# Graph attention with layer norm: counts looked up by a one-hot matmul, listed rows finished beside the last group

## The diff under test

The neighbour counts of the listed rows are no longer stored to a table and gathered. A one-hot of each row's place in its block of 128 is made and turned by TensorE (`mark_home`, `turn_home`, `take_home`), and one matmul with it picks a row of all counts, of which VectorE keeps the right block. `edge_lookup` runs after bank 1 of chunk 4 of the last group, and `edge_parts` after bank 0 of chunk 5 (before: after bank 0 of chunk 7).

A listed row that lies in groups 0 to 6 takes its sum from `g_table`, which has 3,584 rows now, and is finished and scattered in `edge_parts`. For a listed row of the last group, its own part and its weight are scattered into a table of that group's 512 rows (`row_table`, 513 columns), and the last group is then mixed from this table, straight out of PSUM. The last group is finished in two halves, the last bank's rows by VectorE and sent by SyncE. The base matmuls of `edge_bases` stand after chunk 2 of group 3 (before: chunk 1). The gathers of x for the first tile are issued earlier.

```diff
+        def mark_home(dve, a):
+            nc.vector.tensor_scalar(home_i[:, 0:1], edge_sb[:, bass.ds(a, 1), 0], P - 1, None, ALU.bitwise_and)
+            nc.vector.tensor_scalar(home_i[:, 1:2], edge_sb[:, bass.ds(a, 1), 0], P.bit_length() - 1, None,
+                                    ALU.logical_shift_right)
+            dve.drain()
+            nc.vector.tensor_copy(home[:], home_i[:])
+            dve.drain()
+            nc.vector.tensor_scalar(block_mark, lane[:, 0:NT], home[:, 1:2], None, ALU.is_equal)
+            nc.vector.tensor_scalar(hot, lane[:], home[:, 0:1], None, ALU.is_equal).then_inc(hot_made, 1)
+
+        def take_home(dve, a):
+            dve.wait_ge(hot_turned, a + 1)
+            nc.vector.tensor_copy(look, ps_b[:, 2 * P:3 * P]).then_inc(look_made, 1)
+
         def edge_weights(dve, tiles):
             with dve.Fori(0, tiles) as a:
-                dve.wait_ge(nd_in, 16 * a + 16)
+                dve.wait_ge(looked, a + 1)
+                nc.vector.tensor_tensor(block_nd, ps_b[:, 3 * P:3 * P + 2 * NT].rearrange("p (n c) -> p n c", c=2),
+                                        block_mark.unsqueeze(2).to_broadcast([P, NT, 2]), ALU.mult)
+                dve.drain()
+                nc.vector.tensor_reduce(nd[:], block_nd.rearrange("p n c -> p c n"), AX.X, ALU.add)
...
                 nc.vector.scalar_tensor_tensor(one(w_own, a), w_tmp[:, 1:2], 1.0, w_tmp[:, 0:1], ALU.add,
-                                               ALU.subtract).then_inc(nd_used, 1)
+                                               ALU.subtract)
+                mark_home(dve, a + 1)
+                take_home(dve, a + 1)
...
+            def turn_home(a):
+                pe.wait_ge(hot_made, a + 1)
+                nc.tensor.transpose(ps_b[:, 2 * P:3 * P], hot, ident[:]).then_inc(hot_turned, 1)
+
+            def edge_lookup():
+                pe.wait_ge(coef_made, GR)
+                with pe.Fori(0, tiles) as a:
+                    pe.wait_ge(look_made, a + 1)
+                    nc.tensor.matmul(ps_b[:, 3 * P:3 * P + 2 * NT], look, nd_row[:].rearrange("p n c -> p (n c)"),
+                                     start=True, stop=True).then_inc(looked, 1)
+                    turn_home(a + 1)
...
-            multiply_group(pe, SLOT_GROUP, between={1: edge_bases})
+            multiply_group(pe, SLOT_GROUP, between={2: edge_bases})
...
-            multiply_group(pe, GR - 1, between={CH // 2: lambda: spread_sources(0, src_field, src_spread)},
-                           between_banks={0: edge_parts}, count_at=CH // 2)
+            multiply_group(pe, GR - 1, between={2: lambda: turn_home(0), 3: lambda: spread_sources(0, src_field, src_spread)},
+                           between_banks={(CH // 2, 1): edge_lookup, (CH // 2 + 1, 0): edge_parts}, count_at=CH // 2)
...
+            g, half, last = GR - 1, KB // 2, KB - 1
+            mix_last_rows(dve, 0, half)
+            join_stats(dve, g, 0, half, g)
+            mix_last_rows(dve, half, last)
+            scale_rows(dve, g, 0, half, g)
+            mix_last_rows(dve, last, KB)
+            join_stats(dve, g, half, KB, g + 1)
+            scale_rows(dve, g, half, KB, g + 1)
+            dve.wait_ge(shift_made, g + 2)
+            nc.vector.tensor_scalar(y_row[:, last], y_row[:, last], rstd[:, last:KB], shift[:, last:KB], ALU.mult,
+                                    ALU.add).then_inc(last_made, 1)
...
+            nc.scalar.activation(x_row[:, :, H], w_off[:, (GR - 1) * KB:GR * KB], ACT.Copy).then_inc(xpart_made, 1)
+            act.wait_ge(xpart_made, KB * GR + 1)
+            act.dma_start(late_rows, x_row[:]).then_inc(base_sent, 16)
...
+                act.wait_ge(late_sent, 16 * a + 16)
+            for k in range(KB):
+                act.dma_start(x_row[:, k], late_rows[:, k]).then_inc(late_in[k], 16)
```

More of the change, by code:

```diff
@@ L41, in edge_columns, with build @@
     return n
-def build(nc, x, adj_t, adj_diag, pairs, wq_t, bq, wk_t, bk, out, g_table, nd_table, part_table):
+def build(nc, x, adj_t, adj_diag, pairs, wq_t, bq, wk_t, bk, out, g_table, row_table):
     N, H = x.shape
@@ L87, in build @@
         neighbours = sb("neighbours", [P, WIDE * KB], F32)
-        x_row = sb("x_row", [P, KB, H], F32)
+        x_row = sb("x_row", [P, KB, H + 1], F32)
         g_row = sb("g_row", [P, KB, H], F32)
@@ L104, in build @@
         pair_sb = sb("pair_sb", [EP, ET, 2], I32)
-        adj_index = sb("adj_index", [EP, ET], I32)
-        digits_i = sb("digits_i", [EP, ET, 4], I32)
-        index_part = digits_i[:].rearrange("p t f -> p (t f)")[:, 0:3 * ET].rearrange("p (i t) -> p i t", t=ET)
+        adj_index_space = sb("adj_index_space", [P, ET], I32)
+        adj_index = adj_index_space[0:EP]
+        digits_space = sb("digits_space", [P, ET, 4], I32)
+        digits_i = digits_space[0:EP]
+        index_part = digits_i.rearrange("p t f -> p (t f)")[:, 0:3 * ET].rearrange("p (i t) -> p i t", t=ET)
         digits = sb("digits", [EP, ET, 4], BF16)
-        lane_i = sb("lane_i", [EP, P], I32)
-        lane = sb("lane", [EP, P], BF16)
+        lane_i = sb("lane_i", [P, P], I32)
+        lane = sb("lane", [P, P], BF16)
         end_digits = sb("end_digits", [P, 4], F32)
         p_field = sb("p_field", [P, HEADS + 1], F32)
-        adj_val = sb("adj_val", [EP, ET], F32)
+        adj_val_space = sb("adj_val_space", [P, ET], F32)
+        adj_val = adj_val_space[0:EP]
         off_diag = sb("off_diag", [EP, ET], F32)
@@ L116, in build @@
         unit = sb("unit", [EP, ET], F32)
-        live_sum = sb("live_sum", [EP, ET], F32)
+        live_sum_space = sb("live_sum_space", [P, ET], F32)
+        live_sum = live_sum_space[0:EP]
         live_total = sb("live_total", [EP, 1], BF16)
@@ L121, in build @@
         base_total = sb("base_total", [P, 2], F32)
-        place = sb("place", [EP, ET], F32)
+        place_space = sb("place_space", [P, ET], F32)
+        place = place_space[0:EP]
         slot_f = sb("slot_f", [EP, ET], F32)
@@ L148, in build @@
         out_slot = sb("out_slot", [P, ET], I32)
+        late, rep_late = live_sum_space, place_space
+        late_slot = adj_index_space
+        table_row = digits_space[:].rearrange("p t f -> p (t f)")[:, 0:ET + 1]
         ident = sb("ident", [P, P], F32)
@@ L157, in build @@
         row_index = sb("row_index", [P, 1], I32)
+        late_index = sb("late_index", [P, 1], I32)
+        g_ends = sb("g_ends", [P, 1], I32)
         tile_top = sb("tile_top", [P, HEADS + 1], F32)
@@ L160, in build @@
         nd = sb("nd", [P, 2], F32)
+        home_i = sb("home_i", [P, 2], I32)
+        home = sb("home", [P, 2], F32)
         n_free = sb("n_free", [P, 1], F32)
@@ L177, in build @@
         bq_sb, bk_sb = fix, fix_sum
-        fix_part, fix_y = q_sb, k_sb
+        fix_y = k_sb
+        fix_part = x_space[:, 0, 2:4].rearrange("p t h -> p (t h)")[:, 0:H + 1]
         chosen = x_space[:].rearrange("p b t h -> p (b t h)")[0:EP, 0:ET * P // 2].bitcast(BF16).rearrange("p (c j) -> p c j", j=P)
@@ L185, in build @@
         same, younger, apart, pair_out = (pair_space[:, (HEADS + i) * P:(HEADS + i + 1) * P] for i in (4, 5, 6, 7))
+        hot, look = younger, apart
+        block_mark, block_nd = same[:, 0:NT], same[:, NT:3 * NT].rearrange("p (n c) -> p n c", c=2)
         g_src, fix_out = x_space[:, 3, 0], x_space[:, 3, 1]
@@ L260, in build @@
         exp_made = sem("exp_made")
-        nd_sent = sem("nd_sent")
-        nd_in = sem("nd_in")
-        nd_used = sem("nd_used")
+        hot_made = sem("hot_made")
+        hot_turned = sem("hot_turned")
+        look_made = sem("look_made")
+        looked = sem("looked")
+        last_made = sem("last_made")
+        late_ready = sem("late_ready")
+        row_ready = sem("row_ready")
         src_field = sem("src_field")
@@ L276, in build @@
         parts_done = sem("parts_done")
-        part_sent = sem("part_sent")
-        part_in = sem("part_in")
+        late_sent = sem("late_sent")
+        base_sent = sem("base_sent")
+        late_in = [sem(f"late_in{k}") for k in range(KB)]
         x_tiles = x.rearrange("(c t p) h -> c p t h", p=P, t=TC)
@@ L314, in load_rows @@
                     sp.wait_ge(y_made, KB * g)
-                sp.dma_start(x_row[:], x_rows[g]).then_inc(xrow_in, 16)
+                sp.dma_start(x_row[:, :, 0:H], x_rows[g]).then_inc(xrow_in, 16)
             for t in range(TC):
@@ L348, in _ @@
                         load_rows(g)
+            sp.wait_ge(last_made, 1)
+            sp.dma_start(out_rows[GR - 1, :, KB - 1:KB], y_row[:, KB - 1:KB]).then_inc(out_sent, 16)
+            sp.wait_ge(out_sent, 16 * (GR + 2))
         @block.gpsimd
@@ L367, in _ @@
             pool.sem_inc(att_made, 1)
-            pool.sem_inc(nd_used, 1)
-            pool.sem_inc(pair_room, 1)
             pool.wait_ge(index_made, 1)
@@ L400, in _ @@
                 pool.drain()
-            pool.wait_ge(nd_sent, 16 * GR)
+            pool.wait_ge(exp_in, 1)
```

(90 more changed lines are left out.)

20 lines of the change are left out of this document (8 added, 12 removed).

## The computation

```python
# x: (4096, 512) f32; adj: (4096, 4096) of 0 and 1 with a full diagonal, about 2 further ones in a row
# rel_pair_index: (10000, 2), both ends below 1500
def ref(x, adj, pairs, Wq, bq, Wk, bk):
    sub, obj = pairs[:, 0], pairs[:, 1]
    q = (x[sub] @ Wq.T + bq).reshape(-1, 8, 64)
    k = (x[obj] @ Wk.T + bk).reshape(-1, 8, 64)
    att = ((q * k).sum(-1) / np.sqrt(64)).T
    scores = jnp.zeros((8, 4096, 4096)).at[:, sub, obj].set(att)
    scores = jnp.where((1.0 - adj).astype(bool)[None], -jnp.inf, scores)
    scores = scores.at[:, di, di].set(1e-07)
    attn = jax.nn.softmax(scores, axis=2)
    return (attn.sum(axis=0) / 8) @ x

out = layernorm(x + ref(x, adj, ...))
```

## Baseline

| | before |
|---|---|
| median of 3 runs | 485.57 us (485.43 to 486.58) |
| profiled execution | 485.96 us |
| its span | 484.4 us |
| TensorE matmul busy | 462.8 us (96%) |
| VectorE busy | 305.1 us (63%) |
| ScalarE busy | 246.7 us (51%) |
| GpSimd busy | 132.2 us (27%) |

### Its profile

The page is one execution under the profiler, slowest core; times in us unless marked ns, Lnnn a source line. Parts: engine busy times, 40 slices in busy tenths (PEclk is TensorE's granted clock), DMA queues, the critical chain, the costliest instruction groups (busy, mean ns, idle before and its releaser), DMA issues.

```text
span 484.4 us, 6192 instructions
## 1 busy us (share of the span) xinstructions
PE 462.8 (96%) x2230; PEld 212.4 (44%) x2230; DVE 305.1 (63%) x532; ACT 246.7 (51%) x393; POOL 132.2 (27%) x111
## 2 busy tenths in 40 slices
PE   8999999999999998999999999999999999999960
PEld 3344444444444443444544444444544444444420
DVE  6899999934939545729497148703586814871363
ACT  2454777634694652923249337732267733684031
POOL 1003888888888873000020000000000000001121
PEclk9999999999999999999999999999999999999995
DMA  8969999553794964942259957921357743730133
GB/s 273 341 238 413 354 362 338 187 198 89 240 367 134 387 182 153 365 177 87 88 177 406 406 202 255 365 100 53 121 112 281 288 189 116 257 149 2 43 127 115
DMA packets 36193, 105.81 MB, mean 218 GB/s; under 512 B 8962, under 2 KB 9087, under 8 KB 28226
## 3 DMA queue, kind: packets, MB, share of 16 engines
q1 hardware_dynamic: 20194, 86.61, 49.3%
q10 hardware_dynamic: 12736, 16.81, 9.6%
q0 software_dynamic: 3232, 1.98, 2.8%
HBM read 88.22 MB, written 17.33 MB: 218 GB/s over the span
## 4 chain that ended last, share of the span: by engine, by line
PE 53%; POOL 24%; issue 7%; DMA 7%; DVE 5%; SPq 1%; ACT 1%; DVEq 0%; POOLq 0%
PE ps_g L1197 25%; PE ps_g L1198 25%; POOL adj_val L376 24%; DMA adj_raw<-adj_t 4%; PE ps_a L1238 1%; DVE x_lo L566 1%; DMA x_space<-g_table,ends 1%; SPq L320 1%; DVE ind L534 1%; DMA adj_val<-adj_t,adj_index 1%; DVE y_row L490 1%; DMA part_table<-x_space 1%; ACT sel L998 1%; DVE count L551 0%; DVE count L904 0%
## 5 line engine op out<-in xcount | busy, mean ns | idle before, releaser
L1197 PE MATMUL ps_g<-x_hi,sel 128*128 128x512 f16 x768 | 291.2, 379 | 0.6 <-ACT sel L998 0.6
L1198 PE MATMUL ps_g<-x_lo,sel 128*128 128x512 f16 x768 | 291.1, 379 | 0.0
L998 ACT ACTIVATE sel<-ind,down 128x512 bf16<-128x512 bf16 x246 | 155.1, 708 | 102.4 <-DVE ind L534 76.3
L376 POOL DMA_INDIRECT adj_val<-adj_t,adj_index x80 | 119.1, 1489 | 64.4 <-DVE adj_index L600 40.3
L1197 PEld LDWEIGHTS ps_g<-x_hi,sel 128*128 128x128 bf16 x768 | 75.2, 98 | 90.4 <-ACT sel L998 1.0
L1198 PEld LDWEIGHTS ps_g<-x_lo,sel 128*128 128x128 bf16 x768 | 75.1, 98 | 89.5 <-issue 0.7
L534 DVE TENSOR_SCALAR ind<-adj_raw 128x2048 bf16<-128x2048 f32 x62 | 77.4, 1250 | 16.9 <-ACT sel L998 8.9
L551 DVE TENSOR_TENSOR count<-count,ind 128x2048 bf16<-128x2048 bf16 x50 | 61.2, 1225 | 1.6
L406 POOL COPY ends<-edge_sb 128x2 int32 x1 | 0.2, 184 | 193.4 <-DMA nd_table<-nd_row 193.4
L977 ACT ACTIVATE x_hi<-x_space,up 128x512 f16<-128x512 f32 x32 | 20.8, 712 | 39.4 <-DVE up L584 39.4
L1036 ACT ACTIVATE g_row<-ps_g 128x512 f32<-128x512 f32 x28 | 16.0, 591 | 46.6 <-PE ps_g L1198 46.3
(11 more groups left out here) (230 smaller groups left out, 296.5 us busy)
## 6 DMA issues: line engine op xcount, KB each, us to landing
adj_raw<-adj_t SPq DMA_DIRECT2D x62, 1024.0 KB, 6.8
x_row<-x SPq DMA_DIRECT2D x8, 1024.0 KB, 5.8
x_space<-x SPq DMA_DIRECT2D x7, 1024.0 KB, 14.4
g_table<-g_row ACTq DMA_DIRECT2D x7, 1024.0 KB, 5.9
out<-y_row ACTq DMA_DIRECT2D x7, 1024.0 KB, 10.1
adj_raw<-adj_t SPq DMA_DIRECT2D x8, 256.0 KB, 5.7
adj_val<-adj_t,adj_index POOLq DMA_INDIRECT x80, 5.2
x_space<-x SPq DMA_DIRECT2D x4, 256.0 KB, 5.0
```

Of the source, the lines that this page charges most:

```text
L376: pool.indirect_dma_start(out=adj_val[:, c:c + 1], out_offset=None, in_=adj_flat, in_offset=bass.IndirectOffsetOnAxis(ap=adj_index[:, c:c ...
L998: nc.scalar.activation(sel[:, s % SEL_BUFS, t], ind[:, s % IND_BUFS, t], ACT.Copy, scale=down[:, n:n + 1]).then_inc(sel_made, 1)
L1197: nc.tensor.matmul(ps_g[k][:], w, x_hi[:, n], start=(n == 0), stop=False)
L1198: last = nc.tensor.matmul(ps_g[k][:], w, x_lo[:, n], start=False, stop=(n == NT - 1))
```

## On the chip

The edit saved 0.99% of the run time.

| | before | after |
|---|---|---|
| median | 485.50 us (485.09 to 486.58, 4 runs) | 481.66 us (481.07 to 482.00, 4 runs) |
| profiled execution | 485.96 us | 481.96 us |
| its span | 484.4 us | 480.2 us |
| last product of TensorE ends | 467.86 us | 473.32 us |
| from there to the end of the span | 16.5 us | 6.9 us |

The changed kernel takes 0.9901 of the time before (95% interval 0.9874 to 0.9929): 3.8 us faster by the medians, 4.2 us by the spans of the two profiled executions.

The account below looks back on a forecast made before the run. TensorE was taken to bound the kernel up to 467.86 us, then idle 16.5 us. Terms: -9.2 - 1.5 + 5.2 + 1.7 = -3.8 us, giving 481.8 us, 8 chances in 10 for 478.8 to 484.2 us.

Parts of the forecast that it names:

- The tail: After TensorE's last product: 16.5 us of idleness shrinks to 4.0 + 2.9 + 0.4 = 7.3 us, a gain of 9.2 us.
- TensorE's wait of 1.5 us at the base matmul: At the base matmul, now one chunk (6.9 us) later: the wait goes, a gain of 1.5 us.
- The new wait: Inside the lookup: TensorE stands 4.8 us for the next tile's one-hot, plus 0.4 us of new matmuls, once.
- The granted clock: After the stand in the lookup: falls to 1.2 GHz, costing 1.7 us, within 0 to 3.5 us.
- The parts matmul's operand ready in time: At the parts matmul, 5.2 us after the lookup's stand: it should find its operand ready.
- The way to a slower kernel: Rest of the last group: clock stays low for 20 us and more, costs over 10 us, about 489 us; slower: 0.06.

## Looking back

### Why the prediction was right

The forecast was 481.8 us, from 3.8 us less time; 481.66 us was measured, against 485.5 us before. The main cause is that the finish of the listed rows moved out from behind the last product. The kernel before stood 16.5 us after TensorE's last product; now 6.9 us are left, 9.7 us less. That this needs their early finish was shown by putting only their parts matmul (the product that sums their listed neighbours) back to bank 0 of the last chunk, with all the rest as changed: 492.26 us, 10.6 us slower than the changed kernel and slower than the kernel before, because the patched table then landed after the last product, four mixes had to wait for it, and 17.6 us were left. What the early place would bring without the new tables was not measured.

Term by term, in the order of the forecast:

- The tail. Forecast: 7.3 us left of 16.5, by the old steps for the last bank without the waits between them, plus its landing. Measured: 6.9 us (0.3 us to the last bank's mix, 3.7 us to the last send, 2.5 us for its landing, 0.3 us behind it). Right.
- TensorE's wait of 1.5 us at the base matmul in group 3, removed by placing that matmul one chunk later. The count matmul of the last group starts 1.3 us earlier. Right by the trace, within what starts differ by, but not shown by the times. With the base matmuls put back alone the kernel took 482.43 us, 0.8 us more, an interval that overlaps; the wait there was 0.7 us. Its size depends on the run, 0.7 to 1.5 us.
- The new wait. Forecast: TensorE stands 4.8 us for the one-hot of a next tile that VectorE makes only after the weights, and has 0.4 us of new matmuls. Measured: a wait of 4.2 us, and 4.8 us in all from the lookup to the next product. The sum of the two forecasts (5.2 us) was 0.4 us too large. This was on the path in full: with the one-hot made before the lookup instead, the kernel took 475.94 us, 5.7 us less, and TensorE waited 0.8 us in all there.
- The granted clock. Forecast: it falls in that wait as it had in the old tail, and costs 1.7 us, a middle for which no row stood. Measured: it went from 1.00 to 0.50 some 2 us into the standing and was back at 1.00 about 4.7 us after TensorE went on; 24 products took 7.3 us instead of 5.2 us. So 2.2 us, mis-sized by 0.5 us. With 16 unread products filling the standing the clock stayed at 1.00 and the kernel took 479.09 us, 2.6 us less, 2.3 us of it from the count matmul to TensorE's last product; the term is a real one. Its size is not fixed: the same wait cost 1.7 us and 2.8 us in two other kernels that have it, so how near the forecast came here is luck. The Trainium skill, "TensorE: Matmul & The Clock Gate", section "What's actually happening", has the clock at half rate after idleness and at full rate after activity. Both directions are in this trace.
- The parts matmul's operand ready in time: yes, at 448.93 us, and TensorE came to it at 453.3 us.

By these terms the forecast was too slow by 0.5 us for the tail and 0.4 us for the wait, and too fast by 0.2 us for the base matmul and 0.5 us for the clock; it had no term for the matmuls that spread the sources, which now stand ahead of the count and gave 0.2 us. What is left is 0.4 us, by which the profiled spans differ (4.2 us) from the forecast (3.8 us). That the medians meet it to 0.1 us is luck; the mechanism and the range are not. The way to a slower kernel that the forecast named, a clock that stays low for the rest of the group, did not happen.

What the forecast did not see is what the lookup is good for. I held afterwards that counts gathered through a table would do better than the lookup, as in the kernel before. Alone, that took 484.54 us: the gather of 128 counts took 8.1 us because the 1,026 KB store of the last group's rows was issued 2.4 us before it. With the store held back until the counts had landed, the gather took 3.1 us and the kernel 478.55 us. So the lookup keeps the counts clear of that store, and it is not the only way to be faster than the 481.66 us of the lookup as written; but with its wait mended the lookup took 475.94 us and is the better one, since with a table the last bank was mixed 2.0 us later after its product and its tail was 10.6 us instead of 6.9 us. Left open is why stores of the same size at the end took 2.1 to 2.5 us to land in some of these kernels and 3.7 to 5.6 us in others. The slow ones all ran beside gathers for a tile that this input does not have, the quick ones did not; no run took these gathers out.

### What to carry to other kernels

Look first at what runs after the last product: patching of few rows can be done beside the last group, if what it patches is ready in time. Where it stands can decide all: the same new code took 481.66 us with the patching early and 492.26 us with it late. In a loop over tiles that runs once, look at what the producer waits for on behalf of the next pass: here TensorE waited 4.2 us for a tile that does not exist, and paid 2.2 us more in clock. GpSimd's gathers for that tile are worth the same look. Before a small gather on the path, see which large transfer is issued just ahead of it, and hold that one back if it has time.

### What the runs showed of the hardware

- In a wait of 4.2 us the granted clock fell to 0.50 (1.2 GHz) 2.1 us after TensorE's last product, and stayed there 4.7 us into steady products, so that the wait cost 6.4 us. In two other kernels with the same wait it fell after 3.3 and 4.4 us, and the wait cost 7.0 and 5.9 us. With waits of 0.7 and 0.8 us it stayed at 1.00. With the counts by a table it stayed at 1.00 through a wait of 3.5 us and fell in one of 1.4 us that followed after two short matmuls.
- A gather of 128 pairs of counts (1 KB) took 8.1 us from issue to landing beside a store of 1,026 KB issued 2.4 us earlier, and 3.1 us without it.
- 16 products that nobody reads, put into the wait of 4.2 us, did not lengthen it (4.7 us from the lookup to the next product, 4.8 us without them) and kept the clock at 1.00: 479.09 us against 481.66 us.
